# Block deviations spread ahead of the V tiles, first half's parts ahead of the second's, second half's means late, the experts' second layer as three fp32r products

**Profiler page.** How to read it: one execution, slowest core, us unless ns; L and a number is a source line. 1 busy time by engine, 2 the same in 40 slices (tenths; PEclk the granted TensorE clock), 3 DMA queues, 4 the chain that set the end, 5 groups by cost and what they waited for, 6 DMA issues and landing times.

```text
span 323.1 us, 8384 instructions; the slowest of 8 cores (316.2 to 323.1 us)
## 1 busy us (share of the span) xinstructions
PE 302.6 (94%) x3394; PEld 210.0 (65%) x3394; DVE 227.2 (70%) x600; ACT 181.0 (56%) x265; POOL 105.2 (33%) x86
## 2 busy tenths in 40 slices
PE   8599999999979887899989999999999999999975
PEld 8277788887768665674356666656666666666644
DVE  0677989858474463545498998989898888877443
ACT  1504273243214278123268878888887878888860
POOL 0004396690868964220020350304030130310120
PEclk9779999999989979799999999999999999999999
DMA  6998960896032958998824332432333233322001
GB/s 129 318 267 238 275 213 2 197 318 199 2 98 67 206 113 116 256 168 173 231 71 99 99 73 81 99 94 69 91 99 93 58 101 100 88 62 51 2 2 65
DMA packets 28773, 41.07 MB, mean 127 GB/s; under 512 B 7600, under 2 KB 18608, under 8 KB 28096
## 3 DMA queue, kind: packets, MB, share of 16 engines
q1 hardware_dynamic: 28736, 40.54, 49.7%
HBM read 32.83 MB, written 7.70 MB: 125 GB/s over the span
## 4 chain that ended last, share of the span: by engine, by line
PE 55%; POOL 6%; DMA 4%; issue 4%; SPq 2%; DVE 2%; ACT 1%; POOLq 0%; DVEq 0%
PE ps L810 14%; PE ps L830 13%; PE ps L844 13%; PE ps L724 3%; PE ps L944 3%; DMA m_parts<-kmp 2%; POOL arena L480 2%; PE ps L929 2%; DMA qstack<-q_parts 2%; PE ps L1009 2%; PE ps L793 2%; POOL arena L1639 1%; PE ps L784 1%; POOL arena L470 1%; SPq L575 1%
## 5 line engine op out<-in xcount | busy, mean ns | idle before, releaser
L1498 DVE TENSOR_REDUCE arena<-ps 128x1 f32<-128x512 f32 x160 | 104.8, 686 | 25.3 <-PE ps L815 22.3
L1218 ACT ACTIVATE arena<-ps 128x1024 f32<-128x1024 f32 (+1 forms) x96 | 88.0, 918 | 16.1 <-PE ps L830 13.3
L810 PE MATMUL ps<-kstack,qstack 127*32 127x512 bf16 x640 | 73.4, 387 | 0.5 <-DVE arena L1498 0.2
L844 PE MATMUL ps<-arena,vall 128*17 128x256 f32 (+3 forms) x1024 | 63.4, 306 | 0.1
L830 PE MATMUL ps<-qstack,kstack 128*128 128x256 bf16 (+3 forms) x512 | 51.5, 236 | 0.0
L830 PEld LDWEIGHTS ps<-qstack,kstack 128*128 128x128 bf16 x512 | 35.6, 97 | 15.7 <-issue 10.0
L810 PEld LDWEIGHTS ps<-kstack,qstack 127*32 127x32 bf16 x640 | 24.1, 93 | 27.4 <-DVE arena L1498 17.5
L487 POOL TENSOR_SCALAR maskq<-arena 128x256 bf16<-128x256 f32 x7 | 7.5, 1069 | 100.8 <-DVE arena L1491 100.8
L844 PEld LDWEIGHTS ps<-arena,vall 128*17 128x17 f32 x1024 | 35.3, 96 | 7.7 <-ACT arena L1218 1.2
L1106 ACT CAST arena<-arena 128x1024 bf16<-128x1024 f32 (+1 forms) x10 | 9.6, 959 | 38.3 <-POOL arena L1639 38.3
L724 PE MATMUL ps<-wh,xh 128*128 128x512 f32 x64 | 27.3, 427 | 0.6 <-DVE arena L1313 0.6
(11 more groups left out here) (169 smaller groups left out, 515.1 us busy)
## 6 DMA issues: line engine op xcount, KB each, us to landing
k_parts<-arena SPq DMA_DIRECT2D x16, 384.0 KB, 7.1
kstack<-k_parts SPq DMA_DIRECT2D x32, 192.0 KB, 3.4
kstack<-k_parts SPq DMA_DIRECT2D x32, 128.0 KB, 3.1
qstack<-x SPq DMA_DIRECT2D x3, 1024.0 KB, 12.7
arena<-rope SPq DMA_DIRECT2D x4, 512.0 KB, 13.2
qstack<-xt SPq DMA_DIRECT2D x2, 1024.0 KB, 11.4
kstack<-k_parts SPq DMA_DIRECT2D x32, 64.0 KB, 3.2
qstack<-q_parts SPq DMA_DIRECT2D x12, 128.0 KB, 4.4
```

Of the source, the lines that this page charges most:

```text
L810: mm = pe.matmul(o, qstack[0:P - 1, h, q0:q0 + 32], kstack[0:P - 1, h % RING, key:key + BW], start=True, stop=(r > 0), tile_position=(0, at))
L844: mm = pe.matmul(PV[32 * r:32 * r + VW, q0:q1], v4[:, h, j, :], prob[:, i % PROBS, at:at + q1 - q0], start=(j in PV_FIRST), stop=(j in PV_ ...
L1218: nc.scalar.activation(prob[:, i % PROBS, 0:WIDTH[g]], s2_pair(i)[:, 0:WIDTH[g]], ACT.Exp, scale=float(HD) ** -0.5).then_inc(exp_done, 1)
L1498: nc.vector.tensor_reduce(mxp[:, h % 2, n:n + 1], S1[i % 2], AX.X, ALU.max).then_inc(s1_read, 1)
```

**Old kernel.**

| what | value |
|---|---|
| time, median of 3 runs | 321.58 us (321.46 to 357.78) |
| the profiled execution's own time | 324.92 us |
| its span, slowest core (5) | 323.1 us, cores 316.2 to 323.1 |
| busy: TensorE, VectorE, ScalarE, GpSimd | 302.6, 227.2, 181.0, 105.2 us |
| granted clock, mean of core 5 | 0.974 |
| TensorE busy, 110 to 115, 125 to 130 us | 2.57 and 2.55 of 5.00 us |
| granted clock, 80 to 100, 115 to 120, 130 to 135 us | 0.91, 0.66, 0.73 |
| GpSimd busy, 100 to 115 us | 4.89, 4.69 and 4.98 of each 5.00 us |

**Task.**

```python
def layer(x):                                   # x: (1, 2048, 512)
    xn = layernorm(x)
    return x + attn(xn) + ffn(xn)

def attn(xn):                                   # 32 heads of 16, chunks of 64 keys
    q, k, v = rope(xn @ Wq.T), rope(xn @ Wk.T), xn @ Wv.T
    kmean = mean of k over each of the 32 chunks
    gate = q . kmean                            # future chunks -1e30, own chunk +1e30
    allowed = the 4 chunks of the largest gate, and causal
    p = softmax(where(allowed, q . k / 4, -1e30))
    o = p @ v
    g = xn @ Wg1.T @ Wg2.T
    o = o * rsqrt(mean(o * o) + 1e-6) * o_norm_weight * sigmoid(g)
    return o @ Wo.T

def ffn(xn):                                    # 8 experts of rank 64, top 1
    probs = softmax(xn @ Wr.T + br)
    e = argmax(probs)
    y = (xn @ A[e].T) @ B[e].T / 64
    return y * max(probs)
```

**Patch.** The deviations of block 2 are spread behind block 1's projections, ahead of its V tiles, and the banks of the V tiles are chosen so that bank 1 is free for that. VectorE folds blocks 2 and 3 and rotates earlier, ahead of key sums. On GpSimd the passes of units 5 to 9 change their order. The means of the second half are turned and ordered behind the first gates and stored later; the load of the experts' second weights comes earlier. These weights and the hidden values are split into high and low, and the second layer is three fp32r products in place of one in fp32.

```diff
--- before.py
+++ after.py
@@ -92,7 +92,13 @@
-V_BANKS = (0, 1, 6)
+V_BANKS = (0, 1, 6, 0, 6, 0, 1, 6, 0, 1, 6, 0, 1, 6, 0, 1)
+
+
+def v_reads_before(t):
+
+
+    return max((i + 1 for i in range(t) if V_BANKS[i] == V_BANKS[t]), default=0)
@@ -127,7 +133,7 @@
-FOLDS_BEFORE_V = (1, 2, 4, 4)
+FOLDS_BEFORE_V = (1, 3, 4, 4)
@@ -173,7 +179,7 @@
-MISC_USES = [("low rank", 0), ("km turned", 0), ("km ordered", 0), ("logits", 0), ("km turned", 1), ("km ordered", 1), ("gates", 0), ("gates", 1), ("masks", 0),
+MISC_USES = [("low rank", 0), ("km turned", 0), ("km ordered", 0), ("logits", 0), ("gates", 0), ("km turned", 1), ("gates", 1), ("km ordered", 1), ("masks", 0),
              ("max", 0)]
@@ -289,7 +295,7 @@
-        kmT = cs[:, 0].rearrange("p k c -> p (k c)")[:, 0:4 * P]
+        kmT = [cs[:, g].rearrange("p k c -> p (k c)")[:, 0:2 * P] for g in range(2)]
         kmean = sb("kmean", [P, 4, NCH], F32)
@@ -327,8 +333,6 @@
-        hm = stage[:, 0:KT, :]
-
         late = qstack[:].rearrange("p h c -> p (h c)").bitcast(F32)
@@ -343,6 +347,9 @@
         zh, zl = xh[:, 1, :, 0:NQ], xl[:, 1, :, 0:NQ]
+
+        wbh, wbl = wh[:, 1], wl[:, 1]
+        hmh, hml = xh[:, 1, :, 0:NQ], xl[:, 1, :, 0:NQ]
@@ -419,7 +426,10 @@
         h_done = sem("h_done")
-        hm_done = sem("hm_done")
+        hm_high = sem("hm_high")
+        hm_split = sem("hm_split")
+        wb_high = sem("wb_high")
+        wb_split = sem("wb_split")
         g_done = sem("g_done")
@@ -593,21 +603,21 @@
             load_queries(0)
+            sp.wait_ge(st_part[2], 64)
+            sp.wait_ge(st_part[3], 64)
+            sp.dma_start(wb_sb, wb).then_inc(ld_wb, 16)
...
             load_stack(0)
-            sp.wait_ge(st_part[2], 64)
-            sp.wait_ge(st_part[3], 64)
-            sp.dma_start(wb_sb, wb).then_inc(ld_wb, 16)
             load_stack(1)
-            store_means(1)
             store_parts(8)
...
             load_stack(3)
+            store_means(1)
             load_means(1)
@@ -654,7 +664,7 @@
                 pe.wait_ge(ln_inv, n + 1)
-                wait(pe, v_read, (0, 4, 8, 8)[n])
+                wait(pe, v_read, (0, 2, 2, 7)[n])
                 wait(pe, folded, n)
@@ -714,14 +724,14 @@
                     pe.wait_ge(wlv_done, 2)
-                if V_BANKS[t % len(V_BANKS)] == ROW_BANK:
+                if V_BANKS[t] == ROW_BANK:
                     pe.wait_ge(folded, FOLDS_BEFORE_V[n])
...
                     pe.wait_ge(xnq_ready, 1)
-                wait(pe, v_read, t + 1 - len(V_BANKS))
+                wait(pe, v_read, v_reads_before(t))
                 for k in range(KT):
                     for a, b in ((xh, wh), (xh, wl), (xl, wh)):
-                        mm = pe.matmul(ps[:, V_BANKS[t % len(V_BANKS)], :], a[:, n % 2, k, at:at + P], b[:, 1, k, :],
+                        mm = pe.matmul(ps[:, V_BANKS[t], :], a[:, n % 2, k, at:at + P], b[:, 1, k, :],
                                        start=(k == 0 and a is xh and b is wh), stop=(k == KT - 1 and a is xl))
@@ -856,7 +866,7 @@
                 for i in range(2 * g, 2 * g + 2):
-                    mm = pe.matmul(MISC[:, i * NCH:(i + 1) * NCH], kmT[0:NCH, i * P:(i + 1) * P], perm_sb[0:NCH, :],
+                    mm = pe.matmul(MISC[:, i * NCH:(i + 1) * NCH], kmT[g][0:NCH, (i - 2 * g) * P:(i - 2 * g + 1) * P], perm_sb[0:NCH, :],
                                    start=True, stop=True)
@@ -885,11 +895,12 @@
                     project_keys(u, 1)
-                    spread(n)
+                    if n == 1:
+                        spread(1)
                     project_keys(u + 1, 0)
                     project_keys(u + 1, 1)
-                if n == NB - 2:
-                    spread(NB - 1)
+
+                    spread(n + 1)
                 if n < NB - 2:
@@ -905,18 +916,18 @@
             v_tile(9)
-            turn_means(1)
             v_tile(10)
-            order_means(1)
+            gate_factor()
             v_tile(11)
-            gate_factor()
             v_tile(12)
...
             v_tile(13)
+            turn_means(1)
             v_tile(14)
...
             v_tile(15)
+            order_means(1)
@@ -939,9 +950,11 @@
                 if k == 0:
-                    pe.wait_ge(hm_done, t + 1)
-                    pe.wait_ge(ld_wb, 16)
-                mm = pe.matmul(ps[:, 4 + t, :], hm[:, k, t * P:(t + 1) * P], wb_sb[:, k, :], start=(k == 0), stop=(k == KT - 1))
+                    pe.wait_ge(hm_split, t + 1)
+                    pe.wait_ge(wb_split, 2)
+                for a, b in ((hmh, wbh), (hml, wbh), (hmh, wbl)):
+                    mm = pe.matmul(ps[:, 4 + t, :], a[:, k, t * P:(t + 1) * P], b[:, k, :], start=(k == 0 and a is hmh and b is wbh),
+                                   stop=(k == KT - 1 and b is wbl))
                 if k == KT - 1:
@@ -1095,7 +1108,7 @@
                 act.wait_ge(v_done, t + 1)
-                nc.scalar.activation(v4[:, :, t, 0:HD], ps[:, V_BANKS[t % len(V_BANKS)], :].rearrange("p (h d) -> p h d", h=NH),
+                nc.scalar.activation(v4[:, :, t, 0:HD], ps[:, V_BANKS[t], :].rearrange("p (h d) -> p h d", h=NH),
                                      ACT.Copy, scale=rstd[:, t // 4, t % 4:t % 4 + 1]).then_inc(v_read, 1)
@@ -1156,7 +1169,7 @@
                 act.wait_ge(misc_done, misc_at("km turned", g) + 1)
-                nc.scalar.copy(kmT[0:NCH, 2 * g * P:(2 * g + 2) * P], MISC[0:NCH, 2 * g * P:(2 * g + 2) * P]).then_inc(misc_read, 1)
+                nc.scalar.copy(kmT[g][0:NCH, :], MISC[0:NCH, 2 * g * P:(2 * g + 2) * P]).then_inc(misc_read, 1)
@@ -1168,7 +1181,6 @@
             middle(9)
-            turned_means(1)
             act.wait_ge(ld_gate, 32)
@@ -1180,8 +1192,15 @@
                                      ACT.Sigmoid).then_inc(sig_done, 1)
-            for t in range(12, ST):
-                v_copy(t)
+            v_copy(12)
+            v_copy(13)
+            turned_means(1)
+            v_copy(14)
+            v_copy(15)
+
+            act.wait_ge(ld_wb, 16)
+            for i in range(2):
+                nc.scalar.copy(wbh[:, 2 * i:2 * i + 2, :], wb_sb[:, 2 * i:2 * i + 2, :]).then_inc(wb_high, 1)
@@ -1196,7 +1215,7 @@
                 act.wait_ge(ht_done, i + 1)
-                nc.scalar.copy(hm[:, :, i * P:(i + 1) * P], ps[:, 4 + i, :].rearrange("p (k c) -> p k c", k=KT)).then_inc(hm_done, 1)
+                nc.scalar.copy(hmh[:, :, i * P:(i + 1) * P], ps[:, 4 + i, :].rearrange("p (k c) -> p k c", k=KT)).then_inc(hm_high, 1)
@@ -1408,6 +1427,7 @@
             rotate(2)
+            fold(2)
             rotate(3)
@@ -1415,13 +1435,12 @@
                 token_low(3, k)
-            fold(2)
             rotate(4)
+            rotate(5)
+            fold(3)
             key_sums(4)
-            rotate(5)
+            rotate(6)
             key_sums(5)
-            fold(3)
-            rotate(6)
             rotate(7)
@@ -1448,9 +1467,7 @@
             residual(nc.vector, dve, NU - 1)
-            split_means(1)
             lowest(nc.vector, dve, NU - 1)
-            route_weight()
             dve.wait_ge(xn_high, 1)
@@ -1518,6 +1535,12 @@
+            def hidden_low(t):
+
+                dve.wait_ge(hm_high, t + 1)
+                nc.vector.tensor_tensor(hml[:, :, t * P:(t + 1) * P], ps[:, 4 + t, :].rearrange("p (k c) -> p k c", k=KT),
+                                        hmh[:, :, t * P:(t + 1) * P].bitcast(F32), ALU.subtract).then_inc(hm_split, 1)
+
             for bt in range(2):
@@ -1526,12 +1549,16 @@
                     masked(nc.vector, dve, 0)
+                    route_weight()
+            split_means(1)
             dve.wait_ge(lo_done, NU)
...
                 piece(0, n)
+                if n in (1, 2):
+                    hidden_low(n - 1)
             maxima_own(0)
@@ -1650,17 +1677,17 @@
             lowest(nc.gpsimd, pool, 4)
+            residual(nc.gpsimd, pool, 5)
             rotation_sums(6)
-            residual(nc.gpsimd, pool, 5)
             lowest(nc.gpsimd, pool, 5)
+            residual(nc.gpsimd, pool, 6)
             rotation_sums(7)
-            residual(nc.gpsimd, pool, 6)
+            lowest(nc.gpsimd, pool, 6)
             residual(nc.gpsimd, pool, 7)
-            lowest(nc.gpsimd, pool, 6)
+            rotation_sums(8)
             lowest(nc.gpsimd, pool, 7)
-            rotation_sums(8)
+            residual(nc.gpsimd, pool, 8)
             rotation_sums(9)
-            residual(nc.gpsimd, pool, 8)
             lowest(nc.gpsimd, pool, 8)
@@ -1668,6 +1695,11 @@
             masked(nc.gpsimd, pool, 1)
+
+            for i in range(2):
+                pool.wait_ge(wb_high, i + 1)
+                nc.gpsimd.tensor_tensor(wbl[:, 2 * i:2 * i + 2, :], wb_sb[:, 2 * i:2 * i + 2, :], wbh[:, 2 * i:2 * i + 2, :].bitcast(F32),
+                                        ALU.subtract).then_inc(wb_split, 1)
```

**Predicted.** Bound ahead of attention by a chain through GpSimd, the parts' stores and their loads, not TensorE's work. Gates 4 plus second layer 2.7 gave 6.7, less about 0.7: 6 us saved, 315.6 us, range 312 to 319.5.

**After the run.** The kernel now needs 1.0% more time.

The changed kernel takes 325.98 us (325.36 to 326.84, 4 runs), the kernel before on the same chip 322.98 us; the ratio is 1.0101 with a 95% interval of 1.0061 to 1.0141. It is 1% slower; 315.6 us had been forecast.

The account below looks back on a forecast made before the run.

Parts of the forecast that it names:

- a part of 0.7 us for the clock: Whole forecast: about 0.7 us taken off the 6.7 us gain for waits on new splits and TensorE's clock after longer idling.
- The gates 5 us sooner: TensorE's first gates ahead of attention: queries land sooner, so gates start 5 us sooner; 4 left after the second half's means.
- unit 6's parts: GpSimd, first half's parts moved ahead of unit 8's: unit 6's parts estimated ready 5 us sooner.
- the means' store behind them 4 us sooner: Store queue ahead of the gates: the means' store, which took 8.01 us in a crowded queue, starts 4 us sooner.
- Unit 7's parts, the queries, 1.5 to 2 us sooner: GpSimd: unit 7's parts ready only 1.5 to 2 us sooner, since unit 8's sums now precede its last pass.
- Experts' second layer, 2.7 us: TensorE, experts' second layer: three fp32r products (0.71 us) replace one fp32 product (1.13 us); eight of these save 2.7 us.
- The second half's means: TensorE: these means, 0.38 and 0.63 us, move behind the gates, cutting the 5 us gain there to 4.
- The two early waits of TensorE gone: TensorE ahead of the gates: idle times of 1.90 and 2.43 us go, but alone bring nothing to the end.

**Why the prediction was wrong.**

The time was forecast at 315.6 us, 6 us under the kernel before. It came out 1% above: ratio 1.0101, 325.98 us against 322.98.

**Main cause.** On some cores the queries land late, and the slowest core sets the time: the change moves the 1 MB load of the experts' second weights right behind the six query loads. On three cores of eight in the profile the last query load lands 8.2 to 9.9 us after its issue, in place of 4.9 to 5.9 us, and the first gates start at 130.2 to 131.1 us, though TensorE is there at 122 to 123 us; an estimate with a landing of 4.7 us, as on the other cores, puts them at 125.8 to 126.9 us. With all large loads held until the queries had landed, the last one took 4.2 to 4.6 us on every core, so the large loads behind the queries are shown to cause the late landing. The move alone, made in the kernel before, gave landings of 8.4 and 8.8 us and ratio 1.0111 (1.0034 to 1.0187, from three executions; with six slower executions of the kernel before counted in, the means are 0.5% apart).

How much of the 1% this makes is not settled. With the move alone undone in the changed kernel the ratio was 1.0073 (1.0039 to 1.0107), and three cores still landed after 7.0 to 7.2 us, with the key rows' 0.5 MB right behind the queries. With all large loads held it was 1.0123 (1.0065 to 1.0182), as a stack of the first heads then came up to 3.6 us late.

The Trainium skill, DMA: Bandwidth & Descriptors, in the section on queues, rings and completion order, says that data descriptors carry no barrier, so that one issued later may finish before one issued earlier; no run here shows the order inside a DMA engine, only that a load is not safe from what is issued behind it. Why it strikes some cores and not others is not shown. The cores struck in the changed kernel's profile were those whose first loads had also come latest, but with TensorE kept busy ahead of the gates a core was struck (8.9 us) whose first loads had come earliest.

**Second cost.** The forecast let TensorE wait longer at the gates and took off only a part of 0.7 us for the clock behind that. Every core now waits 3.7 to 8.9 us there, where six of eight did not wait before, and the granted clock falls to 0.50 and stays there for 3.1 to 5.9 us behind the wait. From the gates to the end of the second layer it takes 29.5 to 30.8 us in place of 28.3 (29.9 on the one core that the clock struck there before). With TensorE kept busy by unused products it takes 28.1 us on all cores, so the clock costs 1.4 to 2.7 us of this stretch. What this is worth in the time is not settled: that run's interval is 0.9938 to 1.0074, and it leaves out six of ten executions.

**The gates 5 us sooner: wrong, and the step that failed first.** The forecast had unit 6's parts, the last keys of the first half of the heads, ready 5 us sooner, the means' store behind them 4 us sooner, and the gates 5 us sooner by that. In the mean of the eight cores unit 6's parts are ready at 107.9 us in place of 108.7, the means' store starts at 109.0 in place of 109.7, and the last query load lands at 127.2 us in place of 127.3. The means' store, read as 8.01 us in a crowded queue, was also no typical one: it took 7.6 and 8.0 us on the two slowest cores of the kernel before, and 3.0 to 3.5 us on the other six with the same stores around it. These six reached the gates without any wait, at 125.5 to 128.5 us, so a sooner landing alone had nothing to give them. The five cores that have no late landing start their gates at 124.1 to 126.5 us now, about 2 us sooner, and the late ones at 130 to 131 us, which is where the slowest cores were before.

**Unit 7's parts, the queries, 1.5 to 2 us sooner: wrong.** They are ready at 112.6 us in the mean in place of 110.0, and at 114.09 in place of 110.47 on the slowest cores. The sum over GpSimd's passes left out ScalarE, whose unchanged order puts unit 5's middle part behind unit 6's high part; GpSimd waits 5.5 us for middle parts in place of 2.3 to 3.7. But this was not what held the time: with GpSimd's order put back the queries' parts came 4.6 us sooner in the mean, and the kernel still took 325.78 us, as the means' store took longer (7.53 us on one of the slowest cores) and landed no sooner. Why that store is long in some runs and on some cores stays open.

**Experts' second layer, 2.7 us: right in kind, mis-sized.** From its first product to its last it takes 9.2 us in place of 10.5 on all cores, so 1.3 us. Three fp32r products in a row had been priced at 0.71 us from a run of twelve; between the short bf16 products of the scores they take 0.90 us (151.92 to 152.82), since the first and the last of the three take 0.34 and 0.33 us to give way to the next, and not 0.23. The second half's means, now behind the gates, were counted at 1.0 us, so that the whole stretch at full clock is only 0.2 us shorter (28.1 for 28.3 us).

**The two early waits of TensorE gone: in part.** Of 1.90 and 2.43 us, 1.62 and 1.73 us are left in other places. TensorE is at the gates 5.5 us sooner in the mean (121.8 for 127.3 us), and on the slowest cores this only made its wait for the queries longer, as forecast.

**What stays open.** With the move undone and 24 unused products ahead of the gates the kernel was still at ratio 1.0062 (1.0022 to 1.0102), though no landing took over 7.0 us and seven of eight cores had the 28.1 us. In its profile TensorE waits 0.7 to 3.5 us for a stack of the first heads on seven of eight cores, because the output weights' 1 MB load is issued 0.8 to 2.6 us ahead of that stack, where the changed kernel has 4.2 to 6.8 us between them. That this wait is all of the remaining 0.6% was not tested.

**What to carry to other kernels.**

Before a load is moved, look at what it will stand behind and ahead of in its queue: a megabyte right behind the load that everybody waits for made that load land 3.5 to 5 us later on some cores, and with the large loads held back a later stack came right behind another megabyte and was up to 3.6 us late. On eight cores the time is the slowest core's, so read the wait in question, and the store or load that ends it, on all cores, not only on the one that the page shows: a gain that one core promises may be a gain that the others do not have. When the order of one engine is changed, follow the order of the engine that it hands over to.

**What the runs showed that was not expected.**

- A DMA of 128 KB that lands in 4.2 to 4.6 us when nothing large is issued behind it takes 8.2 to 10.0 us on some cores when 1 MB follows 0.7 us later, and up to 8.1 us when 0.5 MB does; the loads before it are not touched (of the six on core 3 of the changed kernel the median is 4.0 us, the last 8.4).
- A longer wait has a price after it ends. Behind a wait of 7.32 us TensorE ran its next V tile at a granted clock of 0.50, twelve products in 5.22 us; at the full clock twelve take 2.8.
- The means' store of 48 KB took 3.0 to 3.5 us on six cores of the kernel before and 7.6 and 8.0 us on two, with the query store 0.6 to 0.7 us behind it on all eight. With the query store 2.4 to 3.8 us behind it (the run with the large loads held) it took 2.8 to 7.1 us. A neighbour in the queue does not tell its time, and sooner query parts alone brought nothing.
